# An attention and expert block on one core: order of the prologue's loads, weight products and stacks, and where the token statistics are taken

## The diff under test

Six things in the prologue and the steps:

- `wk` is loaded first, then the first four tiles of x, then `Wq` in two halves; x comes in 16 pieces of four tiles (256 KB), three of them ahead of the stacks, one after them and the others one in each even step; `w1` and `w2` come in eight pieces of 256 KB in the odd steps up to 15, and the small tables in step 17. Before, all loads were issued ahead of the stacks.
- TensorE turns `wk` and the halves of `Wq`, and makes A ahead of the latents of batch 0; `wv` is turned behind them. ScalarE copies only the high part of A, and VectorE takes the low part straight from PSUM.
- The stacks of batches 0 and 1 are issued by head group (three DMAs, high, high, low, for each group), and not all high parts first.
- Batch 1's queries have buffers of their own (`On`, `rdb`, unused so early), so they don't wait for batch 0's stack.
- Layer norm statistics: 12 tiles in the prologue (before: 40), then the two tiles of one batch at the start of each step from step 1 on (before: 12 tiles in step 0, 4 more behind each of steps 0 to 2).
- The `pow` for the inverse root follows each batch on GpSimd at the end of a step.

```diff
+        PIECES = NT // FIRST
+        HEAD = 3
+        AHEAD = HEAD * FIRST // QT
+        def queries_of(b):
+            return (On[:, :, :].bitcast(F32R), rdb[:, :, :].bitcast(F32R)) if b == 1 else (q_hi, q_lo)
...
             def _(sp):
+                half = H * HD // 2
+                sp.dma_start(wk_sb, Wk_up.rearrange("c h k -> c (h k)")).then_inc(wk_in, 16)
                 sp.dma_start(X[:, 0:FIRST, :], x_tiles[:, 0:FIRST, :]).then_inc(x_in[0], 16)
-                sp.dma_start(wq_sb, Wq.rearrange("d h k -> d (h k)")).then_inc(wq_in, 16)
-                sp.dma_start(wk_sb, Wk_up.rearrange("c h k -> c (h k)")).then_inc(wk_in, 16)
-                sp.dma_start(wv_sb, Wv_up.rearrange("c h k -> c (h k)")).then_inc(wk_in, 16)
-                sp.dma_start(X[:, FIRST:SQ, :], x_tiles[:, FIRST:SQ, :]).then_inc(x_in[1], 16)
+                for n in range(2):
+                    sp.dma_start(wq_sb[:, half * n:half * n + half],
+                                 Wq.rearrange("d h k -> d (h k)")[:, half * n:half * n + half]).then_inc(wq_in[n], 16)
+                load_x(1)
+                sp.dma_start(wv_sb, Wv_up.rearrange("c h k -> c (h k)")).then_inc(wv_in, 16)
                 sp.dma_start(wo_sb, Wout.rearrange("(g a) k o -> (a k) g o", a=2)).then_inc(wo_in, 16)
-                for n in range(1, 4):
-                    sp.dma_start(X[:, SQ * n:SQ * n + SQ, :], x_tiles[:, SQ * n:SQ * n + SQ, :]).then_inc(x_in[n + 1], 16)
-                sp.dma_start(w1_raw[:, :, :], w1.rearrange("e d f -> d e f")).then_inc(ffn_in, 16)
-                sp.dma_start(w2_raw[:, :, :], w2.rearrange("e (a p) d -> p (e a) d", p=P)).then_inc(ffn_in, 16)
...
+                for n in range(2, HEAD):
+                    load_x(n)
...
-                stack_q(0, 0, 0)
-                stack_q(1, 0, 1)
+                def stack_first(b):
+                    hi, lo = queries_of(b)
+                    for t in range(NG):
+                        for k, src, done in ((0, hi, q_hi_done), (2, hi, q_hi_done), (1, lo, q_lo_done)):
+                            sp.wait_ge(done, 2 * b + 2)
+                            sp.dma_start(Qs[b][k * C:(k + 1) * C, G * t:G * t + G, :].bitcast(F32),
+                                         src[t * C:(t + 1) * C, :, :].bitcast(F32)).then_inc(q_stacked[b][t], 16)
+                stack_first(0)
+                stack_first(1)
+                load_x(HEAD)
                 def step(i, r, u, ahead):
                     if later(i, 1):
                         spread_sums(i - 1)
+                    if i % 2 == 0 and HEAD + 1 + i // 2 < PIECES:
+                        load_x(HEAD + 1 + i // 2)
+                    elif i % 2 and i // 2 < 8:
+                        load_w(i // 2)
+                    elif i // 2 == 8:
+                        load_small()
                     if ahead >= 2:
                         stack_q(i + 2, *turn(r, u, 2))
...
             def _(act):
...
-                    act.activation(A_full, SA[:, 0, :], ACT.Copy, scale=float(HD) ** -0.5).then_inc(A_copied, 1)
...
                 copy_xT(0)
+                copy_A()
                 high_latents(0, 0)
-                copy_A()
+                copy_v()
                 high_queries(0, None)
+                copy_xT(1)
                 copy_vo()
-                copy_xT(1)
                 high_latents(1, 1)
-                high_queries(1, (0, 0))
+                high_queries(1, None)
...
             def _(dve):
+                def batch_stats(b):
+                    token_stats(HEAD + b - AHEAD, QT * b, QT)
...
-                token_stats(0, 0, 0, FIRST)
+                token_stats(0, FIRST * 0, FIRST)
...
                 normalize(0)
+                token_stats(1, FIRST * 1, FIRST)
                 normalize(1)
+                dve.wait_ge(A_copied, 1)
+                dve.scalar_tensor_tensor(A_lo[:, :, :].rearrange("p h c -> p (h c)"), SA[:, 0, :], float(HD) ** -0.5,
+                                         A_hi[:, :, :].rearrange("p h c -> p (h c)").bitcast(F32), ALU.mult,
+                                         ALU.subtract).then_inc(A_lo_done, 1)
                 low_latents(0, 0)
-                token_stats(1, 1, FIRST, SQ - FIRST)
-                dve.wait_ge(A_copied, 1)
-                dve.tensor_tensor(A_lo[:, :, :].rearrange("p h c -> p (h c)"), A_full,
-                                  A_hi[:, :, :].rearrange("p h c -> p (h c)").bitcast(F32), ALU.subtract).then_inc(A_lo_done, 1)
                 low_queries(0, None)
-                token_stats(2, 2, SQ, SQ // 2)
+                token_stats(2, FIRST * 2, FIRST)
                 low_latents(1, 1)
-                token_stats(3, 2, SQ + SQ // 2, SQ // 2)
-                token_stats(4, 3, 2 * SQ, SQ // 2)
-                low_queries(1, (0, 0))
+                low_queries(1, None)
...
                 def step(i, r, u, ahead):
+                    if i and AHEAD - 1 + i < B:
+                        batch_stats(AHEAD - 1 + i)
                     if later(i, 1):
                         invert_sums(i - 1)
...
-                        if t == 0 and not later(i, 1):
-                            for p in range(3):
-                                late_stats(p)
...
-                    if not later(i, 3):
-                        late_stats(3 + i)
...
             def _(pe):
...
+                pe.wait_ge(wk_in, 16)
+                turn_small_weights(0, wk_sb)
+                turn_queries(0)
+                turn_queries(1)
+                pe.wait_ge(kT_copied, 1)
+                weights_A(0)
                 transpose_x(0)
+                weights_A(1)
                 pe.wait_ge(wlat_done, 1)
                 latents_by_token(0)
                 latents(0)
-                weights_A()
+                pe.wait_ge(wv_in, 16)
+                turn_small_weights(1, wv_sb)
                 pe.wait_ge(A_lo_done, 1)
                 queries(0, 0)
```

More of the change, by code:

```diff
@@ L103, in preln_block @@
         neg_half = sb("neg_half", [P, SQ], F32)
-        x_in = [sem(f"x_in{i}") for i in range(5)]
-        wq_in, wk_in, wo_in, lat_in, ffn_in = sem("wq_in"), sem("wk_in"), sem("wo_in"), sem("lat_in"), sem("ffn_in")
+        PIECES = NT // FIRST
+        HEAD = 3
+        AHEAD = HEAD * FIRST // QT
+        x_in = [sem(f"x_in{i}") for i in range(PIECES)]
+        wq_in, wk_in, wv_in, wo_in = [sem(f"wq_in{i}") for i in range(2)], sem("wk_in"), sem("wv_in"), sem("wo_in")
+        lat_in, ffn_in = sem("lat_in"), sem("ffn_in")
         consts, zeroed = sem("consts"), sem("zeroed")
         ones_set, selects_begun = sem("ones_set"), sem("selects_begun")
-        k_zeroed, wT_ready, wT_copied, v_copied = sem("k_zeroed"), sem("wT_ready"), sem("wT_copied"), sem("v_copied")
+        k_zeroed, kT_ready, qT_ready, vT_ready = sem("k_zeroed"), sem("kT_ready"), sem("qT_ready"), sem("vT_ready")
+        kT_copied, qT_copied, v_copied = sem("kT_copied"), sem("qT_copied"), sem("v_copied")
         A_ready, A_copied, vo_ready, vo_copied = sem("A_ready"), sem("A_copied"), sem("vo_ready"), sem("vo_copied")
@@ new lines, in load_x, with load_w @@
+                def load_x(n):
+                    sp.dma_start(X[:, FIRST * n:FIRST * n + FIRST, :], x_tiles[:, FIRST * n:FIRST * n + FIRST, :]).then_inc(x_in[n], 16)
+                load_x(1)
+                sp.dma_start(wv_sb, Wv_up.rearrange("c h k -> c (h k)")).then_inc(wv_in, 16)
+                sp.dma_start(wo_sb, Wout.rearrange("(g a) k o -> (a k) g o", a=2)).then_inc(wo_in, 16)
+                for n in range(2, HEAD):
+                    load_x(n)
+                def load_w(n):
+                    e, a = n % 4 * 2, n % 4 * 4
+                    if n < 4:
+                        sp.dma_start(w1_raw[:, e:e + 2, :], w1.rearrange("e d f -> d e f")[:, e:e + 2, :]).then_inc(ffn_in, 16)
+                    else:
+                        sp.dma_start(w2_raw[:, a:a + 4, :], w2.rearrange("e (a p) d -> p (e a) d", p=P)[:, a:a + 4, :]).then_inc(ffn_in, 16)
@@ new lines, in load_small @@
+                def load_small():
+                    sp.dma_start(gw[:, :], gate_w).then_inc(gw_in, 16)
+                    sp.dma_start(gate_rows[:, 0, :], gate_b.rearrange("(o e) -> o e", o=1)).then_inc(gw_in, 16)
+                    sp.dma_start(gate_rows[:, 1, :], rms_w.rearrange("(o e) -> o e", o=1)).then_inc(gw_in, 16)
+                    sp.dma_start(b2_rows[:, :], b2).then_inc(b2_in, 16)
+                    sp.dma_start(b1_rows[:, :], b1.rearrange("e (a p) -> (e a) p", p=P)).then_inc(b1_in, 16)
@@ L247, in stack_q @@
                 def stack_q(b, r, u):
-                    for k, src, done in ((0, q_hi, q_hi_done), (2, q_hi, q_hi_done), (1, q_lo, q_lo_done)):
+                    hi, lo = queries_of(b)
+                    for k, src, done in ((0, hi, q_hi_done), (2, hi, q_hi_done), (1, lo, q_lo_done)):
                         sp.wait_ge(done, 2 * b + 2)
@@ L298, in _, with root_piece, root_batch @@
                 root(0, FIRST, 1)
```

(74 more changed lines are left out.)

5 lines of the change are left out of this document (removed).

## What the kernel has to compute

```python
q = einsum('bld,dhk->blhk', ln(x), Wq)            # H=16, HD=64
latent = einsum('bld,dc->blc', ln(x), Wkv_down)   # C=32
k = einsum('blc,chk->blhk', latent, Wk_up)
v = einsum('blc,chk->blhk', latent, Wv_up)
p = softmax(where(causal, q.k / sqrt(64), -inf))
x = x + einsum('bqhd,hdo->bqo', p @ v, Wout)
xf = ln(x)                                        # 8192 tokens
g = max(softmax(2 * rmsnorm(xf @ gate_w.T + gate_b) * rms_w))
h = gelu(einsum('nd,edh->neh', xf, w1) + b1)      # E=8, 256 hidden
x = x + sum_e((einsum('neh,ehd->ned', h, w2) + b2) * g / (g + 1e-6))
```

## Where the time went without the edit

| | us |
|---|---|
| median of 3 runs | 1008.92 (1008.68 to 1009.54) |
| the profiled execution, its own time | 1009.43 |
| its span | 1007.7 |
| TensorE busy | 952.0 (94%) |
| VectorE busy | 814.6 (81%) |
| ScalarE busy | 641.4 (64%) |
| GpSimd busy | 521.8 (52%) |

### Profiler output for the unedited kernel

One profiled execution on the slowest core, in us unless ns is written; L12 is line 12 of the kernel. 1 busy time (PEld: TensorE's weight loads), 2 busy tenths in 40 slices (PEclk: granted clock), 3 DMA queues, 4 the chain that ended last, 5 costly groups with the idle time before them and its releaser, 6 DMA issues. The chain is left out here.

```text
span 1007.7 us, 24007 instructions
## 1 busy us (share of the span) xinstructions
PE 952.0 (94%) x7822; PEld 768.0 (76%) x7822; DVE 814.6 (81%) x3274; ACT 641.4 (64%) x989; POOL 521.8 (52%) x483
## 2 busy tenths in 40 slices
PE   5489999999999999999999977999999999999997
PEld 4468787878777777878787755888888888888886
DVE  4789998999989898989899865677777777777775
ACT  3036464555555454646455455888888888888886
POOL 2138766675757576767667566433333333333330
PEclk9579999999999999999999988999999999999999
DMA  9624545464555445454645400000000000000000
GB/s 273 156 66 122 137 111 144 109 146 112 128 129 125 123 122 128 119 134 114 144 108 133 121 26 22 0 12 22 10 10 10 10 10 10 10 10 10 10 12 21
DMA packets 55207, 81.28 MB, mean 81 GB/s; under 512 B 9828, under 2 KB 40580, under 8 KB 55108
## 3 DMA queue, kind: packets, MB, share of 16 engines
q1 hardware_dynamic: 51892, 78.96, 31.1%
q10 hardware_dynamic: 3216, 1.07, 0.4%
HBM read 7.64 MB, written 4.19 MB: 12 GB/s over the span
## 5 line engine op out<-in xcount | busy, mean ns | idle before, releaser
L566 DVE CUSTOM_DVE_ANT_0 scores_q<-scores_q,mask 128x128 f32<-128x128 f32 x1008 | 323.3, 393 | 2.9 <-PE scores_q L869 1.4
L658 DVE TENSOR_TENSOR Qstack<-probs,Qstack 128x512 fp32r<-128x512 f32 x256 | 176.8, 691 | 90.5 <-ACT probs L504 89.2
L964 PE MATMUL bank<-Qstack 128*128 128x512 f32 x768 | 217.9, 392 | 4.8 <-DVE Qstack L658 4.6
L445 ACT ACTIVATE probs<-scores_k 128x1536 f32<-128x1536 f32 x126 | 182.9, 1452 | 55.4 <-PE scores_k L884 54.5
L322 POOL TENSOR_SCALAR_AFFINE_SELECT probs<-probs 128x512 f32<-128x512 f32 x256 | 158.9, 644 | 50.2 <-ACT probs L445 49.9
L964 PEld LDWEIGHTS bank<-Qstack 128*128 128x128 f32 x768 | 142.7, 188 | 39.9 <-issue 8.1
L502 ACT ACTIVATE Qstack<-scores_q,b_col 128x512 fp32r<-128x512 f32 x192 | 132.3, 689 | 43.8 <-PE scores_q L957 29.5
L435 ACT ACTIVATE O<-bank 128x256 f32<-128x256 f32 x128 | 45.8, 382 | 162.9 <-PE bank L898 129.8
L566 DVE DVE_READ_ACCUMULATOR2_ANT qmax<- 128x1 f32 x1024 | 143.1, 140 | 0.7
L504 ACT ACTIVATE probs<-scores_q,b_col 128x512 f32<-128x512 f32 x192 | 130.7, 681 | 0.0
L957 PE MATMUL scores_q<-q_hi,Qstack 128*128 128x512 f32 x384 | 122.9, 401 | 0.0
(11 more groups left out here) (157 smaller groups left out, 1699.7 us busy)
## 6 DMA issues: line engine op xcount, KB each, us to landing
Qstack<-q_hi SPq DMA_DIRECT2D x256, 128.0 KB, 2.3
Qstack<-q_lo SPq DMA_DIRECT2D x128, 128.0 KB, 2.4
rdb<-rden SPq DMA_DIRECT2D x128, 128.0 KB, 2.1
out<-probs SPq DMA_DIRECT2D x16, 256.0 KB, 2.3
w_raw<-in_L_ffn_w SPq DMA_DIRECT2D x1, 1024.0 KB, 11.0
X<-in_L_attn_x_bld SPq DMA_DIRECT2D x1, 768.0 KB, 6.7
probs<-in_L_attn_Wq SPq DMA_DIRECT2D x1, 512.0 KB, 4.4
probs<-in_L_attn_Wout SPq DMA_DIRECT2D x1, 512.0 KB, 8.0
```

The source lines that it names most:

```text
L445: act.activation(Pr[(NG * u + t) % PR][:, 0:PG], bank[:, :, :].rearrange("p a q -> p (a q)"), ACT.Exp).then_inc(exp_done, 1)
L566: ins = dve.tensor_tensor_reduce(part, part, late, 1.0, MASKED, ALU.add, ALU.max, qmax[:, G * t + j, min(a_, 1):min(a_, 1) + 1])
L658: dve.tensor_tensor(h_lo[k % NH], hid[k % NH], h_hi[k % NH].bitcast(F32), ALU.subtract).then_inc(hlo_done, 1)
L964: ins = pe.matmul(sum_banks[u][:, :], ws[:, k, :], hs[k % NH], start=(k == 0 and m == 0), stop=(k == HC - 1 and m == 2))
```

## A guess before measuring

Ahead of step 0 a chain of loads, weight products and stacks was taken to bound the kernel, from step 0 on a nearly always busy TensorE. 1008.9 - 13.5 - 2 + 1 = 994.4; predicted 994.5 us, range 990.5 to 1000.

## On the chip

Faster: a run takes 1.4% less time than it did.

| | before | after |
|---|---|---|
| median, us | 1009.23 (4 runs, 1008.68 to 1010.23) | 993.86 (4 runs, 992.94 to 1000.19) |
| the profiled execution, us | 1009.43 | 994.14 |
| its span, us | 1007.7 | 992.4 |

The ratio of the times is 0.986, with a 95% interval of 0.9818 to 0.9902: the kernel is 15.4 us faster by the medians, and 15.3 us by the spans.

What follows compares the result with a forecast made beforehand.

Steps and rivals of the forecast that it cites:

- The opening sentence of the forecast: Ahead of step 0: no engine is full; a chain of loads, weight products and stacks sets the time.
- First term: Prologue, queries of batch 0: start near 14.4 instead of 19.49 with A earlier, fewer copies and small transposes; 5 us gained.
- Second term: Prologue, stack waits: own buffers for batch 1's queries and first head group stacked first; 8 to 9 us gained.
- Third term: Step 0 and neighbours: statistics leave busy VectorE, worth 1 to 3 us; 1 us charged for tiles in 26 later steps.
- The strongest way to the other side: Steps: statistics end after the sums, reciprocals come late, TensorE waits; 27 us lost against 15.5 gained, about 1020 us; slower: 0.03.
- The sum: Whole kernel: 1008.9 - 13.5 - 2 + 1 = 994.4 us.

## Review

### Why the prediction was right

**The main cause.** 13.0 of 15.3 us are waits ahead of step 0: batch 1's first scores start at 38.27 us instead of 51.26. The largest single part is the freed SyncE queue: putting all loads back ahead of the stacks cost 6.1 us at that point. Putting batch 1's queries back into batch 0's buffers cost 3.7; the old order of the stack's parts 0.7; A behind the latents 0.6 (1.2 to 2.0 at the first queries). With one trace for each, the parts below 1 us aren't clear of chance. The parts overlap, and the rest of the weights' new order was never undone, so their sum of 11.1 isn't the 13.0. Read along the time line, the first queries of batch 0 came 4.7 us sooner (weights turned, multiplied and copied sooner), and 8.3 us more were gained from there to batch 1's scores. But the 4.7 us count only because the queue is free: with all loads first, the first queries came 5.6 us sooner than in the kernel before, and the first stack DMA still went out at 27.16 us (26.88 before).

What was saved there did reach the end, as forecast: the lead was 13.0 us at batch 1's first scores and 14.9 behind the last step. The opening sentence of the forecast, that no engine is full ahead of step 0, doesn't hold throughout. From the first maxima to batch 1's scores VectorE is busy all the time, 11.4 us in both kernels, and nothing in the change shortens that.

**First term: the queries of batch 0 five microseconds sooner, near 14.4.** Measured 14.79, 4.7 us sooner. The size was right, the weight of its reasons not. The prediction gave three: A earlier, one copy instead of two, and half as many small transposes ahead. With A put back behind the latents the queries still started at 15.95, so A's place carries 1.2 us, or 2.0 against a trace in which the weights landed as early. The one copy carries 0.5: from the end of A's product to the queries it took 1.4 us in that trace and 1.9 before. The product itself started 3.0 us sooner there (11.03 and not 14.07) with the key weights first, `Wq` turned and copied in halves and the value weights turned later; these three weren't told apart.

**Second term: 8 to 9 us by own buffers and by stacking the first head group first.** Measured 8.3 us. This is the step that was incomplete. The stack in the kernel before wasn't only slow and in a bad order, it was issued late: SyncE was busy issuing loads until 26.8 us, while the high parts were ready near 23.1. The prediction took the first stack's landing in time for granted and said of the loads only that they lie in a queue with slack in the steps. Without that freeing the two terms don't add up: with own buffers, head-group order and all loads first, TensorE still waited 7.5 us for the first stack, and batch 1's scores started at 44.38, 6.9 us sooner than before and not 13 to 14. And the order by head group, which the prediction named as a reason, was worth 0.7 us.

**Third term: 1 to 3 us by statistics that leave step 0, against a charge of 1 us in the steps.** Measured 0.9 us in step 0, both in the whole change and with the new statistics alone in the kernel before, and no charge: most steps kept 17.16 us, VectorE's idle time ahead of the reciprocal fell from 38.7 to 20.5 us, and 1.1 us more were gained by step 29. So the net was 2 us where 1 was forecast. Where those 1.1 us come from isn't settled: in both kernels a few steps are 0.2 to 0.5 us longer than the others, not the same ones, and with the statistics alone in the kernel before a lead of 3.35 us at step 29 was 1.61 behind the last step.

**The strongest way to the other side: statistics that delay the reciprocal, 27 us.** It didn't happen, but the danger was real and larger than said. With the same statistics one place later, behind the reciprocal, the kernel took 1051.8 us, 58 us more than the 993.9 of the change and slower than the kernel before. Each of 26 steps lost 0.97 us to the maxima that came late, 25 us in all, and in 17 of them more was lost, about 36 us in that trace: TensorE's clock fell to 1.2 GHz behind that wait (granted clock 0.83 in steps of 20.65 us, 1.00 in steps of 18.12). The forecast's way had counted 27 us for the waiting and nothing for the clock. The Trainium skill, page "TensorE: Matmul & The Clock Gate", section "What's actually happening", says that "the default state is throttled, and activity releases the throttle"; the trace agrees in part, as the clock fell to 0.50 where TensorE had just waited 0.91 us, and stayed at 1.00 in another step behind the same wait, 0.85 us long.

**The sum** was 994.4, the forecast 994.5 and the result 993.86. That it came within 1 us is in part luck: the gain ahead of step 0 was 13.0 us and not 13.5, the statistics brought 2.0 net and not 1, 0.3 us more came behind the steps, and the largest part of the second term had a cause that the forecast didn't name.

### What to carry to other kernels

Follow the issuing queue as if it were an engine: a small transfer that the next stage waits for may stand behind megabytes that nobody needs yet, and cutting these up isn't enough, they have to be issued after it. Work that must go into every step belongs where its engine already waits for another; one place further on, 1 us of it cost 2.2 us a step. Undo the parts of a bundle one at a time and read a milestone in the trace, not the total: here the ideas that the forecast named gave 3.7 us (own buffers), 0.7 (head-group order) and 0.6 (A first), and the unnamed one, the freed queue, 6.1. And compare such a milestone with its own spread: here the first queries started up to 1.0 us apart in traces of the same code.

### What the runs showed of the hardware

- One wait of about 1 us a step can cost more than its length: with the statistics behind the reciprocal, steps of 20.65 us at a granted clock of 0.83 stood beside steps of 18.12 at 1.00, for the same instructions and the same wait (0.91 and 0.85 us).
- The granted clock's column isn't to be trusted ahead of its first change. In the kernel after it says 1.00 from the start, but 256-column matmuls took 0.41 us in the queries of the prologue and 0.28 us from 47.35 us on. The same shape took 0.41 us in the kernel before between 27.9 and 61.0, where the column says 0.50. So the whole prologue of the kernel after ran at 1.2 GHz. In the kernel before the column says 1.00 from the start to 27 us, and the shape took 0.41 us from 13.64 to 22.01 and 0.28 us from 26.11 to 26.93: only a short stretch of its prologue ran at 2.4 GHz.
- A clock that stays low needs no idle engine: from 8.49 to 18.8 us TensorE of the kernel after is busy all the time by the profile (10.31 of 10.31 us), and its matmuls of the queries took 0.41 us to the end. With batch 1's queries in batch 0's buffers, a kernel of the same code up to there, TensorE did the same work and the clock rose in between: 0.41 us for the queries of batch 0, 0.28 us for those of batch 1 (from 21.00). The sentence of the Trainium skill quoted above ("TensorE: Matmul & The Clock Gate", "What's actually happening") has activity release it; the second trace agrees with that, the first doesn't, and the measurement decides.
- Issuing took SyncE 10.18 us for three loads of x behind 2.3 MB of others, and 13.77 us for 14 pieces of 256 KB, 0.98 us each, where two pieces of the same size at the head of the queue took 0.42 and 0.43 us. A load that has many others ahead of it holds up its issuer longer; that the others' outstanding transfers are the reason isn't shown.
